# Three rounds of graphs in a graph network with routed experts: weights fetched by DMA, and gathers that add into the residual tile

**Profiler page.** How to read it: one execution, slowest core, us unless ns; L and a number is a source line. 1 busy time by engine, 2 the same in 40 slices (tenths; PEclk the granted TensorE clock), 3 DMA queues, 4 the chain that set the end, 5 groups by cost and what they waited for, 6 DMA issues and landing times. The chain is left out here.

```text
span 825.5 us, 12769 instructions
## 1 busy us (share of the span) xinstructions
PE 683.1 (83%) x3459; PEld 539.5 (65%) x3460; DVE 572.5 (69%) x1299; ACT 399.1 (48%) x733; POOL 404.7 (49%) x416
## 2 busy tenths in 40 slices
PE   3899999999997999999999928999999999970000
PEld 2677887787786887777877716677777777750000
DVE  4578878879887879888788756667766677751111
ACT  2345373373472463643733416877777777740000
POOL 3023132554662663655546623500770477777764
PEclk9999999999999999999999967999999999995555
DMA  9217222241240141141231412323473456643222
GB/s 309 76 52 223 109 87 92 71 147 40 71 172 27 57 175 41 50 174 53 88 116 52 128 40 77 127 91 104 153 208 110 124 155 176 186 132 100 76 73 60
DMA packets 55125, 90.87 MB, mean 110 GB/s; under 512 B 7306, under 2 KB 28960, under 8 KB 55074
## 3 DMA queue, kind: packets, MB, share of 16 engines
q1 hardware_dynamic: 35124, 67.66, 24.6%
q0 software_dynamic: 8192, 16.79, 7.0%
q10 hardware_dynamic: 11758, 5.84, 2.6%
HBM read 60.91 MB, written 29.36 MB: 109 GB/s over the span
## 5 line engine op out<-in xcount | busy, mean ns | idle before, releaser
L202 POOL DMA_INDIRECT sorted_x<-xr,rows_now x128 | 135.4, 1058 | 87.2 <-DVEq L329 51.2
L1287 POOL DMA_INDIRECT got<-sorted_y,y_rows x128 | 127.7, 998 | 72.6 <-issue 39.3
L712 POOL TENSOR_TENSOR zh<-zt,hT 128x512 f32<-128x512 f32 x48 | 63.9, 1331 | 197.0 <-ACT zt L803 197.0
L987 PE MATMUL bank<-A,hN_hi 128*128 128x512 f32 x384 | 154.6, 403 | 0.0
L987 PE MATMUL bank<-A,hN_lo 128*128 128x512 f32 x384 | 151.5, 395 | 0.0
L1454 PE MATMUL bank<-A,g_hi 128*128 x368 | 100.0, 306 | 0.0
L1454 PE MATMUL bank<-A,g_lo 128*128 x368 | 90.2, 280 | 0.0
L791 ACT ACTIVATE ag_hi<-bank 128x512 fp32r<-128x512 f32 x48 | 28.6, 596 | 115.3 <-PE bank L987 115.3
L1454 PEld LDWEIGHTS bank<-A,g_hi 128*128 128x128 f32 x368 | 69.2, 188 | 22.8 <-issue 22.8
L987 PEld LDWEIGHTS bank<-A,hN_hi 128*128 128x128 f32 x384 | 72.6, 189 | 17.2 <-DVE hN_lo L877 1.9
L987 PEld LDWEIGHTS bank<-A,hN_lo 128*128 128x128 f32 x384 | 72.6, 189 | 15.4
(11 more groups left out here) (190 smaller groups left out, 1518.9 us busy)
## 6 DMA issues: line engine op xcount, KB each, us to landing
stage<-in_adj_dram SPq DMA_DIRECT2D x64, 512.0 KB, 3.8
xg<-sorted_x SPq DMA_DIRECT2D x46, 256.0 KB, 2.7
sorted_y<-yo SPq DMA_DIRECT2D x46, 256.0 KB, 2.1
sorted_x<-zeros SPq DMA_DIRECT2D x18, 256.0 KB, 2.6
out_dram<-fo ACTq DMA_DIRECT2D x8, 512.0 KB
sorted_x<-xr,rows_now POOLq DMA_INDIRECT x128, 2.4
got<-sorted_y,y_rows POOLq DMA_INDIRECT x128
x<-in_x_dram ACTq DMA_DIRECT2D x2, 512.0 KB, 7.3
```

Source lines behind the costliest of these rows:

```text
L202: self.nc.gpsimd.indirect_dma_start(out=self.sorted_x[round_of(b)], out_offset=bass.IndirectOffsetOnAxis(ap=self.rows_now[:, t, k:k + 1].b ...
L712: nc.gpsimd.tensor_tensor(zh[c][:, :], zt[c][:, :], hidden(l, hT)[:, c, :], ALU.mult).then_inc(zh_done, 1)
L987: ins = nc.tensor.matmul(AG[c][:, :], h[:, t, :], A[g][:, t, CH * c:CH * c + CH], start=(t == 0 and h is hidden(l, hN_hi)), stop=(t == T - ...
L1287: nc.gpsimd.indirect_dma_start(out=got[p][:, t, j, :], out_offset=None, in_=sorted_y[r], in_offset=bass.IndirectOffsetOnAxis(ap=y_rows[:, ...
```

**Timings so far.**

| what | value |
|---|---|
| three timed runs | 825.59, 826.02, 827.17 us |
| span of the profiled execution | 825.5 us |
| PE busy | 683.1 us (83%) |
| VectorE (DVE) busy | 572.5 us (69%) |
| ScalarE (ACT) busy | 399.1 us (48%) |
| GpSimd (POOL) busy | 404.7 us (49%) |
| scatters, GpSimd, x128 | 135.4 us, mean 1058 ns |
| gathers, GpSimd, x128 | 127.7 us, mean 998 ns |

**Task.**

```python
x = x + _L0_gnn_ref(_layernorm(x), adj, weight, w_ih, w_hh, b_ih, b_hh)   # per layer: m = h @ W; aggr = A^T m; h = GRU(aggr, h)
x = x + _L0_ffn_ref(_layernorm(x), Wg, bg, W1, b1, W2, b2)

def _L0_ffn_ref(x, Wg, bg, W1, b1, W2, b2):
    _, idx = jax.lax.top_k(x @ Wg + bg, 2)                        # 2 of 8 experts
    mask = jax.nn.one_hot(idx, 8).sum(axis=-2)
    h = jax.nn.gelu(jnp.einsum('td,edh->teh', xf, W1) + b1)       # 128 -> 256
    y = jnp.einsum('teh,ehd->ted', h, W2) + b2                    # 256 -> 128
    return jnp.einsum('ted,te->td', y, mask)
```

**Modification.**

- The graphs are routed in three rounds (3, 3, 2) in place of two (5, 3), which makes 53 tiles.
- The loop over pairs of graphs and the loop over expert steps are written out in full; there is no loop with a register as its counter left.
- In an expert step, the weights and bias of the first product come by two DMAs on SyncE's queue in place of two copies on VectorE. The first of them wait until the biases have been turned.
- The output bias is added by VectorE from a copy of `b2` in all partitions (an add over 128x256 for each half of a tile) in place of a small matmul per half; ScalarE no longer copies the low half of the result. VectorE does four adds of 128x256 per tile where it did two.
- The rows to gather are worked out by VectorE (five operations for each round, between steps) in place of GpSimd.
- The gathers add the rows that they fetch into `x2` (`compute_op=ALU.add`): for each graph first one row of each node, and, once these have landed, the other. The two halves of neighbouring graphs are interleaved. The sums on VectorE are gone, and `x2` is stored directly.
- The zeroed spare region of `sorted_x` is 7 tiles for each round instead of one.

```diff
-ROUND_GRAPHS = (5, 3)
+ROUND_GRAPHS = (3, 3, 2)
...
-            pair(0)
-            with eng.Fori(1, B // 2 - 1) as it:
+            for it in range(B // 2):
                 pair(it)
-            pair(B // 2 - 1)
...
+            def weights_in(m):
...
+                need(sp, g_made, 2 * m - 2)
+                sp.sem_inc(e_passed, 1)
+                sp.dma_start(f32(w1[k][:, :]), f32(w1_all[:, bass.ds(e, 1), :].rearrange("p o c -> p (o c)"))).then_inc(w1_in[k], 16)
+                sp.dma_start(bias1[k][:, :], b1_all[:, bass.ds(e, 1), :].rearrange("p o c -> p (o c)")).then_inc(w1_in[k], 16)
...
+                if j == 1:
+                    pool.wait_ge(added[0][q % 2], 16 * T * (q // 2 + 1))
...
                 for t in range(T):
-                    for j in range(TOP):
-                        nc.gpsimd.indirect_dma_start(
-                            out=got[p][:, t, j, :], out_offset=None, in_=sorted_y[r],
...
+                    nc.gpsimd.indirect_dma_start(
+                        out=x2[:, T * q + t, :], out_offset=None, in_=sorted_y[r],
+                        in_offset=bass.IndirectOffsetOnAxis(ap=y_rows[:, at:at + 1].bitcast(U32), axis=0),
+                        compute_op=ALU.add).then_inc(added[j][q % 2], 16)
+
+            add(0, 0)
+            for q in range(1, B):
+                add(q, 0)
+                add(q - 1, 1)
+            add(B - 1, 1)
...
-                        act.wait_ge(down, 2 * m + h + 1)
-                        need(act, yo_made, 2 * m + h - 1)
-                        nc.scalar.activation(ylo[h][:, :, :], Y[h][:, :].rearrange("p (t s d) -> p t s d", t=2, s=2)[:, :, 1, :],
-                                             ACT.Copy).then_inc(y_low, 1)
...
+                        nc.vector.tensor_tensor(yb[h][:, :, :], y[:, :, 1, :], b2_all[:, bass.ds(e, 1), :].to_broadcast([P, 2, P]),
+                                                ALU.add).then_inc(y_biased, 1)
...
+                        nc.vector.tensor_tensor(yo[p][:, 2 * h:2 * h + 2, :], y[:, :, 0, :], yb[h][:, :, :], ALU.add).then_inc(yo_made, 1)
...
-                    nc.vector.tensor_copy(bias1[k][:, :], b1_all[:, bass.ds(e, 1), :].rearrange("p o c -> p (o c)"))
-                    nc.vector.tensor_copy(w1[k][:, :], f32(w1_all[:, bass.ds(e, 1), :].rearrange("p o c -> p (o c)"))).then_inc(w1_set, 1)
...
-                        nc.tensor.matmul(Y[h][:, :].rearrange("p (t w) -> p t w", t=2), ones_r[:, :],
-                                         b2_all[:, bass.ds(e, 1), :, :].rearrange("p o s d -> p o (s d)").to_broadcast([2, 2, 2 * P]),
-                                         start=True, stop=False)
```

More of the change, by code:

```diff
@@ L46 @@
 SPARE = E * REG
-RS = SPARE + max(TILES) * CH
+RS = SPARE + (E - 1) * CH
 def round_of(b):
@@ L1095, in experts @@
         b_raw = sb("b_raw", [2 * E, P])
-        b2_raw = sb("b2_raw", [2, E, P])
         w1_all, w2_all = weights.w1, weights.w2
         b1_all = sb("b1_all", [P, E, HC])
[L1099 to L1104, removed]
+        b2_all = sb("b2_all", [P, E, P])
         w1 = [sb(f"w1_{i}", [P, WW], R32) for i in range(2)]
         bias1 = [sb(f"bias1_{i}", [P, HC]) for i in range(2)]
[L1109 to L1112, removed]
+        edges_i = sb("edges_i", [P, E - 1], I32)
+        edges = sb("edges", [P, E - 1])
+        row_in = sb("row_in", [P, MOST])
+        row_less = sb("row_less", [P, MOST, E - 1])
+        row_gone = sb("row_gone", [P, MOST])
+        y_rows = sb("y_rows", [P, B * T * TOP], I32)
         xg = [sb(f"xg{i}", [P, CT, P]) for i in range(2)]
@@ L1118, in experts @@
         g_lo = [[sb(f"g_lo{i}{c}", [P, CH], R32) for c in range(HC)] for i in range(2)]
-        ylo = [sb(f"ylo{h}", [P, 2, P]) for h in range(2)]
+        yb = [sb(f"yb{h}", [P, 2, P]) for h in range(2)]
         yo = [sb(f"yo{i}", [P, CT, P]) for i in range(2)]
-        got = [sb(f"got{i}", [P, T, TOP, P]) for i in range(2)]
-        fo = [sb(f"fo{i}", [P, T, P]) for i in range(2)]
         b_in = sem("b_in")
-        made = sem("made")
+        edges_made = sem("edges_made")
+        row_step = sem("row_step")
+        y_rows_made = sem("y_rows_made")
+        b2_in = sem("b2_in")
         b_turned = sem("b_turned")
@@ L1134, in experts @@
         x_lo = sem("x_lo")
-        w1_set = sem("w1_set")
+        w1_in = [sem(f"w1_set{i}") for i in range(2)]
+        y_biased = sem("y_biased")
         u_full = sem("u_full")
@@ L1140, in experts @@
         down = sem("down")
-        y_low = sem("y_low")
         yo_made = sem("yo_made")
         y_stored = [sem(f"y_stored{i}") for i in range(2)]
-        got_in = [sem(f"got_in{i}") for i in range(2)]
-        summed = sem("summed")
-        fo_made = sem("fo_made")
+        added = [[sem(f"added{j}{i}") for i in range(2)] for j in range(TOP)]
         out_stored = [sem(f"out_stored{i}") for i in range(2)]
@@ L1150, in experts, with round_at @@
         block = ctx.enter_context(nc.Block())
[L1152 to L1160, removed]
+        TABLES = {2: (1, True, False), 4: (1, False, True), 13: (2, True, False), 15: (2, False, True)}
+        ROWS = {6: 0, 10: 1, 17: 2}
+        STEPS = range(-3, M + 1)
         def of(table, m):
-            return table[0:1, m:m + 1] if isinstance(m, int) else table[0:1, bass.ds(m, 1)]
+            return table[0:1, m:m + 1]
         def there(m):
[L1166 to L1188, removed]
+            return 0 <= m < M
+        def round_at(m):
+            return sum(m >= f for f in FIRST_TILE[1:ROUNDS])
         @block.sync
@@ L1192, in _ @@
             sp.dma_start(b_raw[:, :], b1.rearrange("e (c j) -> (e c) j", j=P)).then_inc(b_in, 16)
-            for i in range(2):
-                sp.dma_start(b2_raw[i:i + 1, :, :], b2.rearrange("(o e) d -> o e d", o=1)).then_inc(b_in, 16)
-            def step(n, k, r_in, r_out):
+            sp.dma_start(b2_all[:, :, :], b2.rearrange("(o e) d -> o e d", o=1).to_broadcast([P, E, P])).then_inc(b2_in, 16)
+            sp.wait_ge(weights.low, 1)
+            sp.wait_ge(b_taken, 1)
+            sp.sem_inc(e_passed, 1)
@@ new lines, in weights_in @@
+            def weights_in(m):
+                k = m % 2
+                e = nc.values_load(of(tab_e, m), engines=[mybir.EngineType.SP], min_val=0, max_val=E - 1)
+                need(sp, g_made, 2 * m - 2)
+                sp.sem_inc(e_passed, 1)
+                sp.dma_start(f32(w1[k][:, :]), f32(w1_all[:, bass.ds(e, 1), :].rearrange("p o c -> p (o c)"))).then_inc(w1_in[k], 16)
+                sp.dma_start(bias1[k][:, :], b1_all[:, bass.ds(e, 1), :].rearrange("p o c -> p (o c)")).then_inc(w1_in[k], 16)
@@ L1197, in step @@
+            def step(n):
                 m = n + 3
                 if there(m):
-                    p = 1 - k
+                    r = round_at(m)
+                    if r and m == FIRST_TILE[r]:
+                        sp.wait_ge(plan.padded, 16 * (ROUNDS + E * (r + 1)))
                     need(sp, xt_full, m - 1)
                     sp.sem_inc(e_passed, 1)
-                    row = nc.values_load(of(tab_x, m), engines=[mybir.EngineType.SP], min_val=0, max_val=SPARE)
-                    sp.dma_start(xg[p][:, :, :], sorted_x[r_in][bass.ds(row, CH), :].rearrange("(p t) d -> p t d", p=P)).then_inc(x_in[p], 16)
+                    row = nc.values_load(of(tab_x, m), engines=[mybir.EngineType.SP], min_val=0, max_val=RS - CH)
+                    sp.dma_start(xg[m % 2][:, :, :], sorted_x[r][bass.ds(row, CH), :].rearrange("(p t) d -> p t d", p=P)).then_inc(x_in[m % 2], 16)
+                m = n + 2
+                if there(m):
+                    weights_in(m)
@@ L1204, in step @@
                 m = n - 1
                 if there(m):
-                    p = 1 - k
+                    r = round_at(m)
                     sp.wait_ge(yo_made, 2 * m + 2)
[L1208 to L1239, removed]
+                    at = CH * (m - FIRST_TILE[r])
+                    sp.dma_start(sorted_y[r][at:at + CH, :].rearrange("(p t) d -> p t d", p=P), yo[m % 2][:, :, :]).then_inc(y_stored[m % 2], 16)
+            for n in STEPS:
+                for r in range(1, ROUNDS):
+                    k = n - (FIRST_TILE[r] - 8)
+                    if k == 0:
+                        sp.wait_ge(plan.tab_done, r + 1)
+                        sp.sem_inc(e_passed, 1)
+                        sp.wait_ge(route.scattered, 16 * TOP * T * FIRST_GRAPH[r + 1])
+                        sp.sem_inc(e_passed, 1)
+                    if 0 <= k < E // 2:
+                        plan.pad(sp, r, 2 * k, 2 * k + 2)
+                step(n)
@@ L1252, in _, with add @@
             route.scatter(pool, B - 1, 1, 0, T)
[L1253 to L1268, removed]
-                nc.gpsimd.tensor_copy(y_rows[:, FIRST_GRAPH[r]:FIRST_GRAPH[r + 1], :, :].rearrange("p b t k -> p (b t k)"),
-                                      row_out[:, at]).then_inc(y_rows_made, 1)
-            for r in range(ROUNDS):
-                result_rows(r)
-            for q in range(B):
```

(196 more changed lines are left out.)

26 lines of the change are left out of this document (11 added, 15 removed).

**Estimate beforehand.** TensorE was taken to bound expert steps until 737.5 us, then GpSimd's gathers. From the second round 686 + 3 + 88 x 1.32 + 8 = 813 us, from the last product 809; forecast 811, 797 to 826 in 8 of 10 cases.

**Outcome.** New time over old: 1.0609, so slower.

The changed kernel takes 876.83 us (median of 4 runs, 876.27 to 877.11) against 825.81 us before. The ratio is 1.0609, with a 95% interval of 1.0588 to 1.063. The forecast was 811 us, with a range of 797 to 826.

The account below looks back on a forecast made before the run.

Parts of the forecast that it names:

- 88 x 1.32: GpSimd's gathers left after the second round: 88, at the copying gathers' 1.32 us each, as before the change.
- the gathers that move ahead: First 40 gathers (graphs 0 to 2, less graph 2's second half) issue long before the last product; this is the gain.
- The strongest rival: Adding gathers take GpSimd or the DMA engines longer than copying: at 1.5 us each, end 829 us; slower outcomes 0.15.
- 4.2 us a step: Expert steps: TensorE needs about 4.15 us without the bias matmul, VectorE 3.76 busy plus gaps; 53 steps make 223 us.
- 13 us for what VectorE loses beside the first steps: First expert steps: VectorE lacks slack for routing and tables, and first loads wait for turned biases; some 13 us added.
- the second round stored by 689 us: End of second round at 686 us, 14 steps or 59 us before the last product, plus 3 for the last store.
- the copies leave VectorE: Expert step: VectorE loses its copy of the weights, but has four adds of 0.42 and three subtractions of 0.69 us.
- 8 after the last: After the last gather: 8 us for its landing and the graph's store, 9.3 before, less VectorE's sum.
- TensorE set the pace until the last product at 737.5 us: Kernel before: TensorE bounds expert steps, 4.95 us each, until 737.5 us; then GpSimd alone issues gathers, 1.32 us each.
- The loop over graphs written out: Loops written out: nothing was added to the forecast time for them.

**Why the prediction was wrong.**

**The main cause: an indirect gather that adds keeps GpSimd busy 1.54 us where one that copies takes 0.94, and 88 of them run back to back at the end.** The forecast put 1.32 us for each gather, the pace of the copying ones before, and so 116 us for the 88 that are left when the second round's tiles are stored. They took 1.87 us each, 162.4 us. With the add alone taken out of the changed kernel the same gathers run every 1.28 us, 111.0 us in all, and the time falls from 876.83 to 824.35 us. With the adding gathers put alone into the kernel before, the time rises from 826.65 us (its median beside these runs) to 896.52 us. The failed step is the term "88 x 1.32", and with it the sentence that the change's gain is the gathers that move ahead: 40 did move ahead, worth 53 us at 1.32, but the other 88 took 46 us more than forecast and began 17 us later.

**The strongest rival was named, but too cheap and at too small a chance.** The forecast held that a gather that adds might take GpSimd or the DMA engines longer, gave it 1.5 us and 829 us, and 0.15 for all slower outcomes. The 1.5 us is nearly what such a gather keeps GpSimd busy (1.54), but leaves out the 0.30 us between two. At the measured 1.87 us its own sum gives 689 + 88 x 1.87 + 8 = 862 us. No row of the kernel before had a gather that adds; the range was built as if the copying one's price were known to hold.

**Where the gather's time goes.** It is not the DMA engines: with rows of half the length the gather stayed at 1.542 us on GpSimd while the engines' share in the tail fell from 29.8 to 20.7%. With the add come more packets: 144 for each adding gather against 32 for a copying one, while both fetch 128 rows. That GpSimd spends the time in writing more and smaller packets fits all of these runs, but is not shown: no run changes the packets without the add, and none shows GpSimd's inner work. The Trainium skill, "DMA: Bandwidth & Descriptors", section "SWDGE vs HWDGE vs iDMA", says that for DMAs issued from GpSimd software on it computes the descriptors, and that a DMA that accumulates can be issued only from there; the trace agrees in that the time is GpSimd's and does not follow the bytes. The Trainium skill, "Perfetto Trace Analysis", section "DMA Instruction — SWDGE (GPSIMD)", says that such an instruction's end in the profile is the end of writing descriptors and not of moving data; the trace agrees as far as it goes: the median landing is 3.4 us after the issue in the tail, past the 1.54 us of the record.

**The steps were no longer than forecast, but the stage was.** The forecast took 4.2 us a step, 13 us for what VectorE loses beside the first steps, and the second round stored by 689 us. Undisturbed steps take 3.9 to 4.0 us, less than forecast, yet the round ended at 705.9 us. Two kinds of stall use up what the steps save, and more. One was named: the steps that hold routing on VectorE. In VectorE's timeline after, from 510 to 513 us, the normalisation of the last graph goes ahead of the sums that free the banks of the second product:

```profile
510.38 0.64 DVE L237 BATCH_NORM_AGGREGATE r_mean_var<-r_st 128x2 f32<-128x6 f32 x8
511.05 0.17 DVE L240 TENSOR_SCALAR r_shift<-r_mean_var 128x8 f32<-128x8 f32 x1
511.13 0.16 DVE L241 TENSOR_SCALAR r_veps<-r_mean_var 128x8 f32<-128x8 f32 x1
511.81 0.75 DVE L1319 TENSOR_TENSOR yb<-bank,b_all 128x256 f32<-128x256 f32 x2 [0.52 <-issue]
512.49 0.74 DVE L1325 TENSOR_TENSOR yo<-bank,yb 128x256 f32<-128x256 f32 x2
```

and in TensorE's timeline the second product stands until then, since it waits for `yo` of the tile before:

```profile
510.17 0.39 PE L1394 MATMUL bank<-xT_hi,w 128*128 128x512 f32 x1
513.16 0.58 PE L1410 MATMUL bank<-A,g_hi 128*128 x1 [2.60 <-issue]
```

The waits between 500 and 762 us show how often: the weight loads of the second product stood 34.8 us in 36 waits that the profile puts down to "issue". That they are VectorE's is read from pairs like the one above, in which `yo` ends just before; it was not isolated by a run. In the kernel before, with 4.95 us a step, the weight load that opens the second product there (of the bias matmul) never stood longer than 1.4 us. By themselves these waits did not break the forecast: with the weights and the bias copied by VectorE again they are no shorter (41.0 us in 41 waits, and undisturbed steps of 3.9 to 4.0 us), and yet the second round ends within about 3 us of the forecast. So the 13 us set aside and the shorter steps nearly cover them.

**The other stall was not forecast: the weights by DMA.** The forecast saw the copies leave VectorE and counted no cost for the DMAs that replace them. The same list of waits:

```profile
PEld bank L1410 <- issue: 34.8, 36, 3.5
...
PE bank L1394 <- DMA bias<-b_all: 8.2, 10, 1.5
...
PE bank L1383 <- DMA xg<-sorted_x: 5.7, 5, 2.1
```

TensorE waits for the bias and for tiles, above all where SyncE's queue also carries the zero fills of the next round. With the weights and the bias copied by VectorE again, the second round ended at 692.1 us, 3 us from the forecast, and the time was 867.2 us. It is 288 packets a tile fewer on that queue (51248 against 66512, over 53 tiles). Whether the place in SyncE's queue or the busy DMA engines (0.86 of the time from 620 to 740 us, 0.74 without) make the waits was not isolated, but the runs point to SyncE. With the add alone taken out and the weights still by DMA, the engines are busy 0.75 of that stretch, and TensorE still makes only 685 matmuls in it (687 in the changed kernel, 751 with the copies on VectorE). And SyncE has little time to spare: between 500 and 762 us it stands waiting for a tile's result for 45.5 us, with the copies on VectorE for 143.7.

**The sum, term by term.** Forecast: 689 us to the first of the 88 gathers, 116 for them, 8 after the last: 813. Measured: 705.9, and 169.4 from the first issue to the end: 875.2. So 17 us are the stage and 45 the gathers. With the add and the weights' DMAs both undone the kernel takes 815.27 us, in the forecast's range: the three rounds, the steps without a bias matmul and the loops written out are together a gain, of about 11 us, and the two changes of transport hid it. Some 3 us of it are not theirs: that kernel leaves out the sum of the fetched rows altogether.

**The path in the kernel before was misread too.** The forecast had TensorE set the pace until the last product at 737.5 us, and GpSimd only from there. But the 128 gathers ran in one train from 648.9 to 816.2 us (no pause over 2.2 us), and the wait for the last round's tiles, at the 81st of them, held nothing up:

```profile
753.22 0.94 POOL L1287 DMA_INDIRECT got<-sorted_y,y_rows  x1 [0.30 <-issue]
754.46 0.94 POOL L1287 DMA_INDIRECT got<-sorted_y,y_rows  x1 [0.30 <-issue]
```

So the end hung on when the train began, in both kernels. In the changed one it begins 57.0 us later and is 40 gathers shorter, but takes 162.4 us where 128 took 167.3; the end follows 2.3 us sooner behind it. That is the 49.7 us between the spans of 825.5 and 875.2 us.

**What to carry to other kernels.**

Here an operation that was folded into an indirect DMA was paid for by the engine that issues it, and its price was not that of the copy: measure one adding gather before the sums it saves are counted, above all where gathers run back to back at the end. VectorE's sums, which the add removed, had stood beside the gathers: these waited 0.9 us in all for them, and the end came 2.3 us later behind the last gather. A copy that VectorE makes inside SBUF was not made free by a DMA; look first at what else waits on that queue, and at how much time its issuing engine has to spare.

**What was not expected of the hardware.**

- An indirect gather of 128 rows of 512 bytes takes GpSimd 0.944 us if it copies and 1.542 us if it adds; with rows of 256 bytes it is 1.542 us as well. It makes 32 packets in the first case and 144 in the second.
- The last hidden state of the graph network came at 471.0 us in place of 478.2 (the last VectorE instruction that makes `hT`). The loop over graphs written out, which the forecast counted as nothing, is the likely cause, but was not tried alone: the kernel before with the adding gathers, which keeps the loop, has 476.2, and all the others without it 468.4 to 470.3. The first product of the experts came only 4.1 us earlier (495.5 to 491.4): in the changed kernel SyncE waits for the turned biases until it loads the first tile at 485.0 us.
- The DMAs of 256 KB of weights and 1 KB of biases for each tile, from SBUF to SBUF, delayed the second round by 13.7 us between two profiled executions (9.6 us of time between the medians; 4.9 us at the second round with copying gathers), while VectorE makes the copies in 0.43 and 0.17 us per tile (kernel before) and still keeps up with steps of about 4 us.
